# Retention's running states: tile products, masked by VectorE and summed over tiles by GpSimd

## The chip, the cores and the metric

One core of one Trainium2 chip runs the whole program. The time is device microseconds (us) of one execution. The profile is of one further execution, taken with the hardware profiler. TensorE's clock has two levels here, 1.2 and 2.4 GHz; the profile gives the mean granted share of the full one (0.50 is 1.2 GHz throughout, 1.00 is 2.4 GHz throughout).

## The reference, cut to what matters

The program is an audio tower: it selects tokens, runs a retention layer, a mixture of experts, a cross attention and a second mixture. The change lies in the retention layer, over 8 batches of 512 tokens, 4 heads of 32:

```python
q_f = jax.nn.elu(q) + 1.0
k_f = jax.nn.elu(k) + 1.0
kv_input = jnp.einsum('blhd,blhe->blhde', k_f, v_f) * gate[..., None, None] * dt[None, None, :, None, None]
z_input = k_f * dt[None, None, :, None]
df = jnp.exp(cld)[..., None]
kv_states = jnp.cumsum(kv_input / safe_z[..., None], axis=1) * df[..., None]
z_states = jnp.cumsum(z_input / safe_z, axis=1) * df
out_num = jnp.einsum('blhd,blhde->blhe', q_f, kv_states)
den = jnp.clip(jnp.sum(q_f * z_states, axis=-1, keepdims=True), 1e-05, None)
out = rmsnorm((out_num / den).reshape(B, L, D), mem_w)
return out @ Wp * gate_val
```

The sums over earlier tokens (`cumsum`) are split by tiles of 128 tokens. Within a tile a masked score matrix does them; what came from earlier tiles of the batch is carried by a state of 128 x 132 (128 rows of k, 4 heads of 32 values and one column of ones), one for each of the first three tiles.

## The kernel before, in words

All engines run lists written out by hand, in order, and meet only through semaphores. `retention` has two blocks. The second one, which the change touches, turns rows into features, scores, states and outputs. Its unit is a half: two tiles of a batch, so 16 halves `p`, and every engine runs a loop over `k` with the stages of a half spread over several `k`. Even `k` also carries the work of a whole batch.

For half `p` and batch `b = p // 2` the stages are these.

- SyncE loads the values and gates of batch `b` (`retain_vg`, 512 KB, L783) into one of two places. From the third batch on it waits until `gr_ready` shows that GpSimd has read the gates of batch `b - 2` (L781).
- VectorE rotates and scales the batch (`rotate`, L898 to L903, even `k`), ScalarE makes the exponential, and VectorE scales the values (L911, which waits for the load) and finishes the features (L914, both `finish_features`, odd `k`). GpSimd makes the swapped halves for the rotation (`swap_halves`, L796 and L797).
- TensorE transposes the features (`turn_tiles`, L990), and makes the scores (`score`, L1001). VectorE masks them (`mask`, L942).
- Once per batch, at even `k`, TensorE makes the states (`outer_sums`, L1014): for each of tiles 0 to 2 it sums the products of that tile and all earlier ones in `psW`, 1 + 2 + 3 = 6 matmuls. VectorE masks the result by head into `states` (`keep_states`, L950), which releases `states_ready`.
- TensorE adds scores times values and queries times states (`add_up`, L1029 and L1031; it waits for `states_ready`). VectorE divides (`divide`, L922 to L934). TensorE transposes (`turn_o`, L1042) and projects (`project`, L1051), with a copy by ScalarE between (L852).
- GpSimd turns the root mean square of half `p` into scaled gates (`scale_gate`, L803, L171, L811, which releases `gr_ready`). VectorE multiplies the projection by these (`finish`, L957, which waits for `gr_ready` and the projection), and GpSimd adds the result to the rows (`add_rows`, L816).

At one even `k` VectorE's list is: `finish(k-4)`, `rotate(k/2)`, `divide(k-3)`, `mask(k-2)`, `keep_states(k/2-1)`. At the odd `k` that follows, with that `k`: `finish(k-4)`, `finish_features`, `divide(k-3)`, `mask(k-2)`. GpSimd's list at an even `k` is `add_rows(k-4)`, `scale_gate(k-3)`, at an odd one `add_rows(k-4)`, `swap_halves`, `scale_gate(k-3)`.

Of the kernel before, what the change touches and what calls it, by code (L numbers as in the profile page):

```python
# [20 lines left out]
ALU = mybir.AluOpType  # L21
# [4 lines left out]
P = 128  # L26
B, S, D = 8, 4096, 128
# [4 lines left out]
TB = L // P  # L32
LAT, H0, DH0 = 64, 4, 32
V1 = DH0 + 1
# [444 lines left out]
def retention(nc, a, K):  # L479

    with ExitStack() as ctx:
        sb, _, sem = allocators(nc, ctx, "retention")
        qk = sb("qk", [P, G, 2 * D])
# [20 lines left out]
            "feature_steps", "swapped", "added", "rotated", "lowered", "exped"))  # L504
        features_ready, values_ready = sem("features_ready"), sem("values_ready")
        turned_ready, qkT_copied, scores_ready, probs_ready = sem("turned_ready"), sem("qkT_copied"), sem("scores_ready"), sem("probs_ready")
        outer_ready, states_ready, acc_ready, o_steps, o_done, ms_ready = (sem(n) for n in (
            "outer_ready", "states_ready", "acc_ready", "o_steps", "o_done", "ms_ready"))
        root_steps, gr_ready, oT_ready, oT_copied, y_ready, y_read, y_added = (sem(n) for n in (
# [235 lines left out]
        with ExitStack() as inner:  # L745
# [3 lines left out]
            values = sb2("values", [P, 2, TB, H0, V1])  # L749
# [5 lines left out]
            states = sb2("states", [P, TB - 1, H0 * V1])  # L755
# [19 lines left out]
            with nc.Block() as block:  # L775
# [9 lines left out]
                @block.gpsimd  # L785
                def _(pool):
                    hw = DH0 // 2

                    def swap_halves(b):

                        if b > 0:
                            pool.wait_ge(added, b)
                        x = rows_of(b).rearrange("p (g d) -> p g d", d=DH0)
                        s = swap[:].rearrange("p (g d) -> p g d", d=DH0)
                        table = turn_s[:].rearrange("p i j h d -> p (i j h) d")
                        pool.tensor_tensor(s[:, :, 0:hw], x[:, :, hw:DH0], table[:, :, 0:hw], ALU.mult).then_inc(swapped, 1)  # L796
                        pool.tensor_tensor(s[:, :, hw:DH0], x[:, :, 0:hw], table[:, :, hw:DH0], ALU.mult).then_inc(swapped, 1)  # L797

                    def scale_gate(p):

                        b, s = p // 2, p % 2
                        pool.wait_ge(ms_ready, 2 * (p + 1))
                        pool.tensor_scalar(root[:, s], ms[:, s], 1.0 / D, RMS_EPS, ALU.mult, ALU.add).then_inc(root_steps, 1)  # L803
                        pool.wait_ge(root_steps, 2 * p + 1)
                        inverse_root(pool, K, root[:, s], root[:, s]).then_inc(root_steps, 1)
                        pool.wait_ge(root_steps, 2 * p + 2)
                        pool.wait_ge(rows_in[b % 2], 16 * (b // 2 + 1))
                        if p > 1:

                            pool.wait_ge(y_added, p - 1)  # L810
                        pool.tensor_tensor(gr[:, s], vg[:, b % 2, 2 * s:2 * s + 2, D:2 * D], root[:, s, :, None].to_broadcast([P, 2, D]), ALU.mult).then_inc(gr_ready, 1)  # L811

                    def add_rows(p):
                        pool.wait_ge(y_read, p + 1)
                        rows = K.hidden[:, tile_of(p, 0):tile_of(p, 2), :]
                        pool.tensor_tensor(rows, rows, gr[:, p % 2], ALU.add).then_inc(y_added, 1)  # L816

                    swap_halves(0)
                    for k in range(HALVES + 4):
                        if 0 <= k - 4:  # L820
                            add_rows(k - 4)
                        if k % 2 == 1 and (k + 1) // 2 < B:
                            swap_halves((k + 1) // 2)
                        if 0 <= k - 3 < HALVES:
                            scale_gate(k - 3)
# [43 lines left out]
                def _(dve):  # L869
# [75 lines left out]
                    def keep_states(b):  # L945
                        dve.wait_ge(outer_ready, b + 1)
                        if b > 0:

                            dve.wait_ge(acc_ready, 2 * b)
                        dve.tensor_tensor(states[:], psW[:, 0:(TB - 1) * H0 * V1].rearrange("p (c n) -> p c n", c=TB - 1),  # L950
                                          K.const("headblock")[:, None, :].to_broadcast([P, TB - 1, H0 * V1]), ALU.mult).then_inc(states_ready, 1)

                    def finish(p):

# [27 lines left out]
                def _(pe):  # L982
# [22 lines left out]
                    def outer_sums(b):  # L1005

                        s = b % 2
                        pe.wait_ge(values_ready, b + 1)
                        if b > 0:

                            pe.wait_ge(states_ready, b)
                        for c in range(TB - 1):
                            for i in range(c + 1):
                                mm = pe.matmul(psW[:, c * H0 * V1:(c + 1) * H0 * V1], qk[:, b * TB + i, D:2 * D],  # L1014
                                               values[:, s, i].rearrange("p h e -> p (h e)"), start=(i == 0), stop=(i == c), skip_group_check=True)
                        mm.then_inc(outer_ready, 1)

                    def add_up(p):
# [1007 lines left out]
```

## Time and profile before

| what | value |
|---|---|
| median of 3 runs | 2566.67 us (2566.52 to 2570.68) |
| profiled execution, its own time | 2565.7 us |
| span of the profiled execution, first to last instruction | 2563.9 us |
| mean granted clock of TensorE over the span | 0.906 |
| the second retention block | about 194 to 350 us of the span |
| L1014, the 6 products of a batch | 96 records of 128x132 in the trace, 21.0 us in all |
| L950, masking of the states | 8 of 128x396, 0.560 us each |
| load of values and gates (L783), issue to landing | 3.3 / 3.4 / 4.5 us (least, median, most) |

Busy times overlap between engines and say little of what bounds a stage. In the block of interest, the timeline of an engine gives each instruction's start and duration, and in brackets how long the engine had sat idle before it and what ended that. A wait put down to "issue" is one whose releaser the trace does not name. A matmul in 32 bits leaves two records; neighbours of one line are merged in the timelines, so that "x12" are the 6 matmuls of a batch.

### The profile page before, as it was taken

To read this page: it belongs to the slowest core of one execution; us is meant where nothing else is said; L and a number is where in the kernel's file an instruction comes from. 1 tells how busy PE (TensorE), PEld (TensorE's weight loads), DVE (VectorE), ACT (ScalarE), POOL (GpSimd) and SP (SyncE) were. 2 spreads that over 40 slices of the span, in tenths; PEclk is the share of its full clock that TensorE was granted. 3 is DMA by queue.
4 is the path that set the end of the run, shared out by engine and by line. 5 is a ranking of instruction groups with operands and counts; after the bars stand their busy time and mean duration, and the time that the engine had idled before them with its cause. 6 is when DMAs were issued, how large, how long until landed. Compare 5 with 4: busy or idle time off the path is not lost. (4 is left out here: it accounts for less than half of the span.)

```text
span 2563.9 us, 52063 instructions
## 1 busy us (share of the span) xinstructions
PE 2198.0 (86%) x14633; PEld 1720.5 (67%) x14634; DVE 2013.9 (79%) x3286; ACT 1737.3 (68%) x4879; POOL 1449.3 (57%) x1420
## 2 busy tenths in 40 slices
PE   4466876738999999999999999999999999667873
PEld 3345765636777777777776777776777777556762
DVE  6967753047999999999998999998999999565554
ACT  2253213527888888888887888887888888135552
POOL 3634434644666666666665666665666666325552
PEclk9776667968999999999999999999999999769987
DMA  7421040112222222222221222222222222411114
GB/s 248 120 75 41 25 116 28 43 46 62 71 61 62 62 69 65 64 61 62 68 68 51 68 68 62 62 61 62 63 61 71 66 62 53 112 31 39 39 37 115
DMA packets 144034, 173.13 MB, mean 68 GB/s; under 512 B 31536, under 2 KB 98224, under 8 KB 141872
## 3 DMA queue, kind: packets, MB, share of 16 engines
q1 hardware_dynamic: 125520, 150.15, 21.6%
q0 software_dynamic: 8192, 16.87, 2.6%
q10 hardware_dynamic: 10208, 4.66, 0.7%
q8 instruction: 64, 1.05, 0.2%
q14 instruction: 50, 0.41, 0.1%
HBM read 53.07 MB, written 17.87 MB: 28 GB/s over the span
## 5 line engine op out<-in xcount | busy, mean ns | idle before, releaser
L1948 POOL TENSOR_TENSOR attend_weights<-attend_weights,attend_scales 128x512 f32<-128x512 f32 x1024 | 1037.1, 1045 | 574.8 <-DVE attend_scales L1865 574.8
L1843 DVE TENSOR_REDUCE attend_maxima<-attend_psL 128x16 fp32r<-128x1024 f32 x512 | 624.4, 1219 | 100.2 <-PE attend_psL L1758 100.2
L1859 DVE TENSOR_REDUCE attend_sums<-attend_weights 128x16 f32<-128x1024 f32 x512 | 618.7, 1208 | 0.1
L1911 ACT ACTIVATE attend_turned<-attend_psT 128x512 f32<-128x512 f32 x1024 | 555.1, 596 | 8.3 <-PE attend_psT L1777 7.6
L1777 PE MATMUL attend_psT<-consts,attend_weights 128*128 128x128 f32 x4096 | 532.2, 273 | 0.8 <-POOL attend_weights L1948 0.8
L1777 PEld LDWEIGHTS attend_psT<-consts,attend_weights 128*128 128x128 f32 x4096 | 478.9, 140 | 66.5 <-POOL attend_weights L1948 1.3
L1791 PE MATMUL attend_psA<-attend_turned,attend_value_ring 128*64 128x256 f32 x4096 | 498.8, 386 | 0.8 <-ACT attend_turned L1911 0.8
L1904 ACT ACTIVATE attend_weights<-attend_psL,attend_maxima 128x64 f32<-128x64 f32 x2048 | 448.1, 330 | 53.2 <-DVE attend_maxima L1843 53.2
L1757 PE MATMUL attend_psL<-attend_key_ring,attend_q_high 128*128 128x512 f32 x1024 | 431.9, 422 | 12.3 <-issue 10.7
L1758 PE MATMUL attend_psL<-attend_key_ring,attend_q_low 128*128 128x512 f32 x1024 | 405.4, 396 | 0.0
L1791 PEld LDWEIGHTS attend_psA<-attend_turned,attend_value_ring 128*64 128x64 f32 x4096 | 271.6, 136 | 154.7 <-issue 43.7
L1896 ACT ACTIVATE attend_weights<-attend_psL 128x512 f32<-128x512 f32 x512 | 313.8, 613 | 8.9 <-PE attend_psL L1767 8.9
L1899 ACT ACTIVATE attend_weights<-attend_weights 128x512 f32<-128x512 f32 x256 | 162.4, 634 | 134.6 <-DVE attend_weights L1853 130.0
L1767 PE MATMUL attend_psL<-attend_maxima,cross_ident_r 128*128 128x512 f32 x512 | 221.8, 433 | 5.8 <-DVE attend_maxima L1843 5.8
L1757 PEld LDWEIGHTS attend_psL<-attend_key_ring,attend_q_high 128*128 128x128 f32 x1024 | 194.7, 190 | 41.5 <-issue 15.2
L1758 PEld LDWEIGHTS attend_psL<-attend_key_ring,attend_q_low 128*128 128x128 f32 x1024 | 195.3, 191 | 33.7 <-issue 3.8
L1853 DVE TENSOR_TENSOR attend_weights<-attend_psL,attend_maxima 128x512 f32<-128x512 f32 x256 | 177.1, 692 | 30.1
L1767 PEld LDWEIGHTS attend_psL<-attend_maxima,cross_ident_r 128*128 128x128 f32 x512 | 96.3, 188 | 116.4 <-DVE attend_maxima L1843 98.6
L1351 POOL DMA_INDIRECT moe2mix_rows<-normed,moe_source x72 | 69.7, 969 | 137.4 <-DVE moe2mix_result L1500 65.4
L1435 ACT ACTIVATE moe2mix_hidT<-moe2mix_psH,moe_b 128x128 f32<-128x128 f32 x288 | 82.1, 371 | 52.6 <-remote 28.5
L1479 DVE TENSOR_TENSOR moe1mix_result<-moe1mix_psY,moe_b 128x128 f32<-128x128 f32 x40 | 11.6, 292 | 114.0 <-PE moe1mix_psY L1389 87.0
L1379 PE MATMUL moe2mix_psH<-moe2mix_rowsT,moe2mix_w_tile 128*128 128x128 f32 x576 | 89.4, 303 | 10.0 <-ACT moe2mix_w_tile L1426 8.1
(322 smaller groups left out, 2551.4 us busy)
## 6 DMA issues: line engine op xcount, KB each, us to landing
attend_key_ring<-keys SPq DMA_DIRECT2D x512, 128.0 KB, 2.2
attend_value_ring<-values SPq DMA_DIRECT2D x128, 256.0 KB, 2.5
select_xbuf<-in_x_dram SPq DMA_DIRECT2D x16, 1024.0 KB, 6.1
select_emb<-L_attn_video_embeds_dram ACTq DMA_DIRECT2D x16, 256.0 KB, 4.6
values_gates<-project_vg SPq DMA_DIRECT2D x8, 512.0 KB, 2.6
retain_vg<-values_gates SPq DMA_DIRECT2D x8, 512.0 KB, 3.4
moe2back_back<-result SPq DMA_DIRECT2D x8, 512.0 KB, 7.2
normed<-moe2route_normed SPq DMA_DIRECT2D x4, 520.0 KB, 9.4
```

The costliest lines, as they stand in the source:

```text
L1757: pe.matmul(psL[:, j, :], q_high[p][h][:, tile], key_ring[:, k // 2, h, :], start=True, stop=False, skip_group_check=True)
L1758: pe.matmul(psL[:, j, :], q_low[p][h][:, tile], key_ring[:, k // 2, h, :], start=False, stop=(SHIFTED_BY[j] != "TensorE"), skip_group_chec ...
L1767: pe.matmul(videos(psL[:, j, :]), ident_r[:], maxima[:, j, :, None].to_broadcast([P, VC, FR]), start=False, stop=True, skip_group_check=Tr ...
L1777: mm = pe.matmul(psT[:, j % 2, k * P:(k + 1) * P], weights[:, 4 * parity + j, k * P:(k + 1) * P], ident, is_transpose=True, start=(k == 0) ...
L1791: mm = pe.matmul(psA[head_rows(h), r * 2 * P:(r + 1) * 2 * P], value_ring[:, slot, h, t, :], turned[:, parity, t, h].rearrange("p t l -> p ...
L1843: dve.tensor_reduce(maxima[:, both, :].rearrange("p j v -> p (j v)"), psL[:, both, :].rearrange("p j (v f) -> p (j v) f", f=FR), X, ALU.ma ...
L1853: dve.tensor_tensor(videos(weights[:, 4 * parity + j, :]), videos(psL[:, j, :]), maxima[:, j, :, None].bitcast(F32).to_broadcast([P, VC, F ...
L1859: dve.tensor_reduce(sums[:, both, :].rearrange("p j v -> p (j v)"), weights[:, both, :].rearrange("p j (v f) -> p (j v) f", f=FR), X, ALU. ...
L1896: act.activation(into, psL[:, j, :], ACT.Exp).then_inc(exped, 1)
L1904: ins = act.activation(into[:, video], psL[:, j, video], ACT.Exp, bias=maxima[:, j, v:v + 1].bitcast(F32))
L1911: act.activation(turned[:, parity, :, h, t, :], psT[:, j % 2, :].rearrange("p (k q) -> p k q", k=SUB), ACT.Copy).then_inc(turned_copied, 1)
L1948: pool.tensor_tensor(w, w, scales[:, s, :, None].to_broadcast([P, VC, FR]), ALU.mult).then_inc(normalised, 1)
```

## The change

TensorE no longer sums: `outer_sums` makes one product for each of tiles 0 to 2, 3 matmuls in place of 6. VectorE masks the three products as before, but releases a new semaphore, `blocks_kept`. GpSimd then adds product 0 to product 1 and the result to product 2 (`add_states`, two additions of 128x132, the second waits for the first through `blocks_added`), and releases `states_ready`. In GpSimd's list `add_states(k/2-1)` stands first at each even `k` from 2 on.

```diff
--- before.py
+++ after.py
@@ -504,6 +504,7 @@
             "feature_steps", "swapped", "added", "rotated", "lowered", "exped"))
         features_ready, values_ready = sem("features_ready"), sem("values_ready")
         turned_ready, qkT_copied, scores_ready, probs_ready = sem("turned_ready"), sem("qkT_copied"), sem("scores_ready"), sem("probs_ready")
+        blocks_kept, blocks_added = sem("blocks_kept"), sem("blocks_added")
         outer_ready, states_ready, acc_ready, o_steps, o_done, ms_ready = (sem(n) for n in (
             "outer_ready", "states_ready", "acc_ready", "o_steps", "o_done", "ms_ready"))
         root_steps, gr_ready, oT_ready, oT_copied, y_ready, y_read, y_added = (sem(n) for n in (
@@ -815,8 +816,19 @@
                         rows = K.hidden[:, tile_of(p, 0):tile_of(p, 2), :]
                         pool.tensor_tensor(rows, rows, gr[:, p % 2], ALU.add).then_inc(y_added, 1)
 
+                    def add_states(b):
+                        pool.wait_ge(blocks_kept, b + 1)
+                        for c in range(1, TB - 1):
+                            ins = pool.tensor_tensor(states[:, c, :], states[:, c, :], states[:, c - 1, :], ALU.add)
+                            if c < TB - 2:
+                                ins.then_inc(blocks_added, 1)
+                                pool.wait_ge(blocks_added, (b * (TB - 3)) + c)
+                        ins.then_inc(states_ready, 1)
+
                     swap_halves(0)
                     for k in range(HALVES + 4):
+                        if k >= 2 and k % 2 == 0 and k // 2 - 1 < B:
+                            add_states(k // 2 - 1)
                         if 0 <= k - 4:
                             add_rows(k - 4)
                         if k % 2 == 1 and (k + 1) // 2 < B:
@@ -948,7 +960,7 @@
 
                             dve.wait_ge(acc_ready, 2 * b)
                         dve.tensor_tensor(states[:], psW[:, 0:(TB - 1) * H0 * V1].rearrange("p (c n) -> p c n", c=TB - 1),
-                                          K.const("headblock")[:, None, :].to_broadcast([P, TB - 1, H0 * V1]), ALU.mult).then_inc(states_ready, 1)
+                                          K.const("headblock")[:, None, :].to_broadcast([P, TB - 1, H0 * V1]), ALU.mult).then_inc(blocks_kept, 1)
 
                     def finish(p):
 
@@ -1009,10 +1021,9 @@
                         if b > 0:
 
                             pe.wait_ge(states_ready, b)
-                        for c in range(TB - 1):
-                            for i in range(c + 1):
-                                mm = pe.matmul(psW[:, c * H0 * V1:(c + 1) * H0 * V1], qk[:, b * TB + i, D:2 * D],
-                                               values[:, s, i].rearrange("p h e -> p (h e)"), start=(i == 0), stop=(i == c), skip_group_check=True)
+                        for i in range(TB - 1):
+                            mm = pe.matmul(psW[:, i * H0 * V1:(i + 1) * H0 * V1], qk[:, b * TB + i, D:2 * D],
+                                           values[:, s, i].rearrange("p h e -> p (h e)"), start=True, stop=True, skip_group_check=True)
                         mm.then_inc(outer_ready, 1)
 
                     def add_up(p):
```

Two places of the engines' lists show what moves. The first is GpSimd's, over an odd and an even `k` and the start of the next odd one, in the middle of the block (`retain_ms` are the sums of squares from `divide`, `retain_gr` the scaled gates, `hidden` the rows). Before:

```order
L803 TENSOR_SCALAR retain_root<-retain_ms 128x2 [waits retention_ms_ready]
L171 TENSOR_TENSOR retain_root<-retain_root,consts 128x2 [waits retention_root_steps]
L811 TENSOR_TENSOR retain_gr<-retain_vg,retain_root 128x256 [waits retention_y_added,retention_values_gates_in1,retention_root_steps]
L816 TENSOR_TENSOR hidden<-hidden,retain_gr 128x256 [waits retention_y_read]
L803 TENSOR_SCALAR retain_root<-retain_ms 128x2 [waits retention_ms_ready]
L171 TENSOR_TENSOR retain_root<-retain_root,consts 128x2 [waits retention_root_steps]
L811 TENSOR_TENSOR retain_gr<-retain_vg,retain_root 128x256 [waits retention_y_added,retention_values_gates_in1,retention_root_steps]
L816 TENSOR_TENSOR hidden<-hidden,retain_gr 128x256 [waits retention_y_read]
L796 TENSOR_TENSOR retain_swap<-retention_qk,retention_turn_s 128x32x16 [waits retention_added]
L797 TENSOR_TENSOR retain_swap<-retention_qk,retention_turn_s 128x32x16
```

With the change (lines are shifted: L803 is L804, L811 is L812, L816 is L817, L796 is L797):

```order
L804 TENSOR_SCALAR retain_root<-retain_ms 128x2 [waits retention_ms_ready]
L171 TENSOR_TENSOR retain_root<-retain_root,consts 128x2 [waits retention_root_steps]
L812 TENSOR_TENSOR retain_gr<-retain_vg,retain_root 128x256 [waits retention_y_added,retention_values_gates_in1,retention_root_steps]
L822 TENSOR_TENSOR retain_states<-retain_states 128x132 [waits retention_blocks_kept]
L822 TENSOR_TENSOR retain_states<-retain_states 128x132 [waits retention_blocks_added]
L817 TENSOR_TENSOR hidden<-hidden,retain_gr 128x256 [waits retention_y_read]
L804 TENSOR_SCALAR retain_root<-retain_ms 128x2 [waits retention_ms_ready]
L171 TENSOR_TENSOR retain_root<-retain_root,consts 128x2 [waits retention_root_steps]
L812 TENSOR_TENSOR retain_gr<-retain_vg,retain_root 128x256 [waits retention_y_added,retention_values_gates_in1,retention_root_steps]
L817 TENSOR_TENSOR hidden<-hidden,retain_gr 128x256 [waits retention_y_read]
L797 TENSOR_TENSOR retain_swap<-retention_qk,retention_turn_s 128x32x16 [waits retention_added]
L798 TENSOR_TENSOR retain_swap<-retention_qk,retention_turn_s 128x32x16
```

Ahead of the first `add_rows` and the `scale_gate` behind it there now stand two additions, the first of which waits for VectorE's masking of the same `k`.

The second is TensorE's, at the same even `k` (`retain_psW` are the products, `retain_psS` the scores, `retain_psA` the sums that `divide` takes). Before:

```order
L1029 MATMUL retain_psA<-retain_states,retain_qkT 128x132 [waits retention_o_done,retention_states_ready,retention_probs_ready]
L1031 MATMUL retain_psA<-retain_values,retain_probs 128x33 x4
L1029 MATMUL retain_psA<-retain_states,retain_qkT 128x132
L1031 MATMUL retain_psA<-retain_values,retain_probs 128x33 x4
L1014 MATMUL retain_psW<-retain_values,retention_qk 128x132 [waits retention_states_ready,retention_values_ready]
L1014 MATMUL retain_psW<-retain_values,retention_qk 128x132 x5
L1001 MATMUL retain_psS<-retain_qkT 128x128 [waits retention_probs_ready,retention_qkT_copied]
L1001 MATMUL retain_psS<-retain_qkT 128x128 x7
L1042 MATMUL retain_psO<-consts,retain_o 128x128 [waits retention_oT_copied,retention_y_read,retention_o_done]
```

With the change:

```order
L1040 MATMUL retain_psA<-retain_states,retain_qkT 128x132 [waits retention_o_done,retention_states_ready,retention_probs_ready]
L1042 MATMUL retain_psA<-retain_values,retain_probs 128x33 x4
L1040 MATMUL retain_psA<-retain_states,retain_qkT 128x132
L1042 MATMUL retain_psA<-retain_values,retain_probs 128x33 x4
L1025 MATMUL retain_psW<-retain_values,retention_qk 128x132 [waits retention_states_ready,retention_values_ready]
L1025 MATMUL retain_psW<-retain_values,retention_qk 128x132 x2
L1013 MATMUL retain_psS<-retain_qkT 128x128 [waits retention_probs_ready,retention_qkT_copied]
L1013 MATMUL retain_psS<-retain_qkT 128x128 x7
L1053 MATMUL retain_psO<-consts,retain_o 128x128 [waits retention_oT_copied,retention_y_read,retention_o_done]
```

The products between `add_up` and `score` go from 6 to 3; nothing else in TensorE's list moves. SyncE's list is the same, and its load still waits for `gr_ready`.

## Rows read from the trace of the kernel before

**Rows 1.** Busy time by engine, 210 to 350 us; last: clock, DMA share, GB/s.

```profile
210.00:350.00 140.00, 119.23 (x816) 107.35 (x814) 97.62 (x187) 30.28 (x46) 60.21 (x75) 0.67 0.07 23
```

**Rows 2.** Waits, 205 to 355 us: engine, line, releaser: total us, times, longest.

```profile
DVE retain_probs L942 <- issue: 11.7, 5, 2.5
...
DVE retain_values L911 <- DMA retain_vg<-values_gates: 6.7, 5, 2.9
```

**Rows 3.** Waits of SyncE's queue, 195 to 350 us: total us, times, longest.

```profile
SPq L783 <- POOL retain_gr L811: 113.2, 6, 23.8
```

**Rows 4.** Timeline of VectorE: start, duration, line, operation [idle before].

```profile
232.87 0.56 DVE L950 TENSOR_TENSOR retain_states<-retain_psW,consts 128x396 f32<-128x396 f32 x1
...
234.37 0.75 DVE L911 TENSOR_TENSOR retain_values<-retain_vg,retain_gate 128x512 f32<-128x512 f32 x1 [0.61 <-DMA retain_vg<-values_gates]
235.04 2.29 DVE L914 SCALAR_TENSOR_TENSOR retention_qk<-retain_turn,retain_low 128x1024 f32<-128x1024 f32 x1
...
247.92 0.56 DVE L950 TENSOR_TENSOR retain_states<-retain_psW,consts 128x396 f32<-128x396 f32 x1
...
251.98 0.88 DVE L911 TENSOR_TENSOR retain_values<-retain_vg,retain_gate 128x512 f32<-128x512 f32 x1 [2.94 <-DMA retain_vg<-values_gates]
252.78 1.21 DVE L914 SCALAR_TENSOR_TENSOR retention_qk<-retain_turn,retain_low 128x1024 f32<-128x1024 f32 x1
...
267.22 0.56 DVE L950 TENSOR_TENSOR retain_states<-retain_psW,consts 128x396 f32<-128x396 f32 x1
...
269.47 1.23 DVE L911 TENSOR_TENSOR retain_values<-retain_vg,retain_gate 128x512 f32<-128x512 f32 x1 [1.36 <-DMA retain_vg<-values_gates]
...
286.34 0.56 DVE L950 TENSOR_TENSOR retain_states<-retain_psW,consts 128x396 f32<-128x396 f32 x1
...
287.95 1.25 DVE L911 TENSOR_TENSOR retain_values<-retain_vg,retain_gate 128x512 f32<-128x512 f32 x1
...
305.12 0.56 DVE L950 TENSOR_TENSOR retain_states<-retain_psW,consts 128x396 f32<-128x396 f32 x1
305.60 0.41 DVE L957 TENSOR_TENSOR retain_gr<-retain_psO,retain_gr 128x256 f32<-128x256 f32 x1
307.34 1.26 DVE L911 TENSOR_TENSOR retain_values<-retain_vg,retain_gate 128x512 f32<-128x512 f32 x1 [1.33 <-DMA retain_vg<-values_gates]
...
324.24 0.56 DVE L950 TENSOR_TENSOR retain_states<-retain_psW,consts 128x396 f32<-128x396 f32 x1
...
325.75 0.84 DVE L911 TENSOR_TENSOR retain_values<-retain_vg,retain_gate 128x512 f32<-128x512 f32 x1 [0.51 <-DMA retain_vg<-values_gates]
...
335.11 1.22 DVE L942 TENSOR_TENSOR retain_probs<-retain_psS,consts 128x1024 f32<-128x1024 f32 x1 [0.64 <-DVE retain_ms L934]
336.25 0.56 DVE L950 TENSOR_TENSOR retain_states<-retain_psW,consts 128x396 f32<-128x396 f32 x1
...
339.12 0.17 DVE L922 TENSOR_TENSOR retain_den<-retain_psA,retention_floor 128x8 f32<-128x8 f32 x1 [1.98 <-PE retain_psA L1031]
```

**Rows 5.** Timeline of TensorE, the sums of L1014 at two speeds.

```profile
300.21 2.99 PE L1014 MATMUL retain_psW<-retain_values,retention_qk 128*128 128x132 f32 x12
...
332.73 1.60 PE L1014 MATMUL retain_psW<-retain_values,retention_qk 128*128 128x132 f32 x12
```

**Rows 6.** Timeline of GpSimd, 251 to 307 us.

```profile
251.04 1.28 POOL L797 TENSOR_TENSOR retain_swap<-retention_qk,retention_turn_s 128x512 f32<-128x512 f32 x1
...
295.95 1.63 POOL L816 TENSOR_TENSOR hidden<-hidden,retain_gr 128x256 f32<-128x256 f32 x1 [0.69 <-DVE retain_gr L957]
302.25 0.19 POOL L803 TENSOR_SCALAR retain_root<-retain_ms 128x2 f32<-128x2 f32 x1 [4.66 <-DVE retain_ms L934]
302.53 0.71 POOL L171 TENSOR_TENSOR retain_root<-retain_root,consts 128x2 f32<-128x2 f32 x1
303.31 0.61 POOL L811 TENSOR_TENSOR retain_gr<-retain_vg,retain_root 128x256 f32<-128x256 f32 x1
306.09 0.73 POOL L816 TENSOR_TENSOR hidden<-hidden,retain_gr 128x256 f32<-128x256 f32 x1 [2.16 <-DVE retain_gr L957]
```

## The prediction

> **What bounds the kernel now.** The change lies in the second retention block, so I read that stage alone. The windows view comes first: between 210 and 350 us TensorE is busy 119.23 of 140.00 us, VectorE 97.62, GpSimd 60.21, at a granted clock of 0.67 [rows 1]. TensorE is the nearest to full, at a clock that is mostly the lower of its two levels, and GpSimd looks as if it had room. But no engine is full, so the waits come next. VectorE waits 11.7 us, in 5 places, ahead of L942, the mask of the scores, and 6.7 us, in 5 places, at L911 for the load of values and gates [rows 2]. SyncE's own waits then tell what holds that load back: six times it waited for L811, GpSimd's scaled gates [rows 3]. So the loop is a ring through all engines, and one link of it is: GpSimd's gates, load, L911. That link is already the last to arrive in five batches.
>
> The timeline of VectorE gives each batch a fixed point, the end of L950, here called K (start plus 0.56). I number batches from 0. For batches 1 to 6, K is 233.43, 248.48, 267.78, 286.90, 305.68 and 324.80 us, for batch 7 it is 336.81. L911 of the next batch starts 0.94, 3.50, 1.69, 1.05, 1.66 and 0.95 us behind K in these six, 9.79 us in all [rows 4]. It can, since the gates that release its load are done ahead of K or about then: L811 at 303.31 ends at 303.92, 1.76 us ahead of that batch's K, and L911 starts at 307.34, that is 3.42 us from gates to L911 [rows 4, 6].
>
> **The products.** Six matmuls become three. At the lower clock the six take 2.99 us, at the higher 1.60 [rows 5], so half of it, 1.5 or 0.8 us, goes. They stand directly ahead of the scores that L942 waits for. Five waits sum to 11.7 us with 2.5 the longest [rows 2], so none is under 1.7, and each can give back the whole 1.5 us of the lower clock: 7.5 us. In batch 7 L942 waited 0.64 [rows 4], less than 0.8, and gives all of it. **Gain: 8.1 us.** The masking keeps its form and its 0.56 us.
>
> **The additions and what they stand in front of.** In GpSimd's list the two additions come first at an even k, and they wait for K of that same k. Behind them are queued `add_rows` and then `scale_gate`, whose gates were done ahead of K and can't be any more. What runs from K to the gates is:
>
> - a step from one engine to the next: 0.09 us, as between the end of L803 and the start of L171 [rows 6];
> - two additions of 128x132. No row has that shape. On GpSimd 128x2 took 0.19 and 128x256 0.73 us [rows 6]; I take 0.46 by a straight line between, as the shape lies halfway, and keep 0.19 and 0.73 as ends. With a step between: 0.46 + 0.09 + 0.46 = 1.01 us;
> - `add_rows`, 0.73 us, the value of an undisturbed one, as VectorE stands still then [rows 6];
> - `scale_gate`, 302.25 to 303.92: 1.67 us [rows 6].
>
> Together 3.50 us. The load and its steps add the 3.42 us above, so L911 starts at K + 6.92 in six batches (the load of batches 2 to 7 waits for `gr_ready`; those of the first two don't). 6 x 6.92 = 41.52, less the 9.79 of before: **loss, 31.7 us.** VectorE can't go round it: its list has `finish` (which needs the same gates, K + 3.6) and then L911. TensorE goes on with `add_up` and the next scores, but then waits for `divide`, which stands behind L914 in VectorE's list. So the delay goes once around the ring.
>
> **What comes back.** VectorE's wait lets GpSimd's swap pass by. Where L911 waited 2.94 us, the swap's second half ended at 252.32 and L914, from 252.78, took 1.21 us; in four of the six batches the two overlapped and L914 took 2.29; L911 took 1.23 to 1.26 in three, 0.88 at 251.98 [rows 4, 6]. With the change `finish` ends at K + 3.6 + 0.4, `add_rows` at K + 4.8 and the swap, two times 1.28, at K + 7.4, ahead of L914 at K + 7.7. So 4 x 1.08 + 1.1 = **5.4 us back.**
>
> **Both ends.** In batch 0 nothing is queued behind the additions but the swap. The states come 1.1 us later behind K, and K comes earlier by about the product time saved: I put 0 there. At the end, `finish` behind batch 7's K ends at 336.81 + 3.6 + 0.4 = 340.8, and `divide`, which began at 339.12 [rows 4], follows it: **loss, 1.7 us.** From there to the block's end all hangs on `divide`.
>
> What GpSimd's contention may do at batch 0 is where a row and a rule meet. L816 took 0.73 us alone and 1.63 beginning beside a VectorE instruction [rows 6]. By the Trainium skill (SBUF — State Buffer, the section on its two separate sides) a VectorE operation with two SBUF inputs and a GpSimd one that reads SBUF exclude each other for a whole instruction, whichever is second. The two durations agree in direction. For batch 0, where VectorE goes on to L911 and L914 at once, that would hold the additions back by about 2.0 us (an estimate, 0.75 + 1.21 for these two undisturbed [rows 4]) and the sum would be 21.9 in place of 19.9; in the other batches VectorE stands still meanwhile, and the rule changes nothing.
>
> **Sum.** 31.7 - 8.1 - 5.4 + 1.7 = 19.9 us. The profiled execution took 2565.7 us, so 2585.6; the median of the runs is 1.0 above it, so **2586.6 us**. The blocks before and behind stand at barriers and keep their times.
>
> **Rivals.**
>
> - *The clock stays low all through.* TensorE now waits for `divide` in each batch, and in the stretches where the trace shows the higher clock it gave 15.05 and 12.01 us between two K [rows 4]. At the lower clock L911 to the next K took 15.80 us (251.98 to 267.78), 14.3 with the products halved; with 6.92 ahead, 21.2 per batch. Five intervals: 106.0 against 91.4 before, + 14.6; the sixth 21.2 against 12.0, + 9.2; first interval - 1.5, end + 1.7: + 24.0, 2590.7 us. By the Trainium skill (TensorE: Matmul & The Clock Gate, Part 1) half rate is the default and activity lifts it, which speaks for this one; the 0.67 of rows 1 shows that the block has been between the levels anyway.
> - *The clock stays high.* Then VectorE's list sets the pace: 234.37 to 248.48, 14.1 us, less 1.08 for L914 and some 0.1 more for L911, 13.1 [rows 4]; 20.0 per batch. 5 x 20.0 - 91.4 = + 8.6; the sixth 6.92 + 11.06 - 0.64 = 17.3, + 5.3; - 1.5 + 1.7: + 14.1, 2580.8 us. Fewer columns and longer gaps speak against it.
> - *Only `finish` is late, the load isn't.* L911 at K + 4.05: 6 x 4.05 - 9.8 = 14.5, nothing back from the swap, - 8.1 + 1.7: + 8.1, 2574.8 us. It needs a load that is requested earlier; the six waits for L811 [rows 3] speak against it.
> - *The other side: GpSimd isn't in the way and the products count.* If the gates came no later than now, as they would if the additions overtook nothing that the ring needs, 8.1 us would be left as gain: 2558.6 us. The point where it turns: the 19.9 us of loss over six batches are 3.3 each, so L911 would have to start at K + 3.6, and the load with its steps alone takes 3.42. GpSimd's 60.21 busy of 140.00 speaks for it, its order of work against.
> - *No change:* the same mechanism just at that point.
>
> **How the numbers follow.** 0.2%, 5.1 us, is about what a measurement of this kernel can tell from no change. Chances: the forecast 0.54, low clock 0.18, high clock 0.12, `finish` only 0.07, the gain 0.05, no change 0.04. Faster 0.05, same 0.04, slower 0.91. The range goes from 2576 (high clock, and additions of 0.19 us: 14 x 0.27 = 3.8 less, rounded out) to 2597 (low clock, additions of 0.73: 3.8 more, and 2.3 more if batch 0's two take the 1.63 of the disturbed L816). What it leaves out below holds 0.16.
>
> **What the changed profile would show.** Right: L783 still released by the gates, and VectorE's wait for the load at L911 grown from 6.7 us to some 17 (six times K + 4.0 to K + 6.9), with about 3.5 us of wait ahead of `finish` in each batch put down to GpSimd's gates; L911 near K + 6.9; distances between two K of 20 to 21.5 us; L942's waits down by 1.5 each; L914 at 1.2 us. Wrong: L911 near K + 4 or earlier, gates done ahead of K, additions that take well over 1 us each, or a block that ends no later than 350 us.

## The result, and the profile after

The change is slower: 2585.1 us, median of 10 runs, against 2566.0 for the kernel before on the same chip. The ratio is 1.0077, with a 95% interval of 1.0065 to 1.0089, that is 17 to 23 us. The forecast was 2586.6. The profiled execution took 2580.1 us, 14.4 more than the one shown of before; most single runs of either kernel lie within 5 or 6 us of their median, so one pair of profiles does not give the difference. One of the ten runs of before took 3636.8 us; the ratio is that of the others.

The windows view of the block, with the columns of [rows 1]:

```profile
210.00:365.00 155.00, 122.66 (x710) 109.58 (x706) 83.45 (x168) 28.89 (x43) 54.44 (x84) 0.52 0.07 21
```

Over 155 us VectorE is busy 83.45 where it was 97.62 over 140, and the granted clock is 0.52 in place of 0.67. The stage got longer with every engine busy for a smaller share of it, so it is waits that grew. The waits view of the block, beside [rows 2]:

```profile
DVE retain_gr L969 <- POOL retain_gr L812: 25.4, 7, 3.6
...
PE retain_psO L1053 <- DVE retain_o L939: 21.1, 7, 3.9
...
DVE retain_values L923 <- DMA retain_vg<-values_gates: 17.8, 6, 3.5
...
DVE retain_probs L954 <- issue: 6.0, 5, 1.2
...
PE retain_psA L1042 <- POOL retain_states L822: 3.2, 1, 3.2
```

Before, the first two of these were:

```profile
PE retain_psO L1042 <- DVE retain_o L927: 10.9, 8, 3.0
...
DVE retain_gr L957 <- POOL retain_gr L811: 1.8, 3, 0.6
```

Seven times `finish` (now L969) waits 3.6 us for GpSimd's gates, and in all six batches L923, which was L911, waits for the load: 17.8 us for 6.7 before. TensorE's waits for `divide` grew from 10.9 to 21.1. The five waits for the scores fell from 11.7 to 6.0, that is by 1.1 each, near the 1.3 that the three missing products take (2.99 us [rows 5] less 1.67, below). SyncE's load still waits six times for the gates, as in [rows 3]:

```profile
SPq L784 <- POOL retain_gr L812: 135.4, 6, 30.7
```

One batch in VectorE's timeline, beside [rows 4]. K, the end of the masking (now L962), is 317.15:

```profile
316.59 0.56 DVE L962 TENSOR_TENSOR retain_states<-retain_psW,consts 128x396 f32<-128x396 f32 x1
320.78 0.42 DVE L969 TENSOR_TENSOR retain_gr<-retain_psO,retain_gr 128x256 f32<-128x256 f32 x1 [3.63 <-POOL retain_gr L812]
324.00 1.02 DVE L923 TENSOR_TENSOR retain_values<-retain_vg,retain_gate 128x512 f32<-128x512 f32 x1 [2.80 <-DMA retain_vg<-values_gates]
324.94 1.21 DVE L926 SCALAR_TENSOR_TENSOR retention_qk<-retain_turn,retain_low 128x1024 f32<-128x1024 f32 x1
...
327.63 1.22 DVE L954 TENSOR_TENSOR retain_probs<-retain_psS,consts 128x1024 f32<-128x1024 f32 x1
...
337.13 1.23 DVE L954 TENSOR_TENSOR retain_probs<-retain_psS,consts 128x1024 f32<-128x1024 f32 x1 [1.20 <-issue]
338.27 0.56 DVE L962 TENSOR_TENSOR retain_states<-retain_psW,consts 128x396 f32<-128x396 f32 x1
```

`finish` starts at K + 3.63, L923 at K + 6.85, and the next K is 338.83, 21.68 later.

GpSimd's timeline of the same batch, beside [rows 6], with the additions of batch 0 ahead of it ("x2" are both additions):

```profile
212.78 2.24 POOL L822 TENSOR_TENSOR retain_states<-retain_states 128x132 f32<-128x132 f32 x2 [9.29 <-DVE retain_states L962]
...
317.23 1.00 POOL L822 TENSOR_TENSOR retain_states<-retain_states 128x132 f32<-128x132 f32 x2 [9.54 <-DVE retain_states L962]
318.19 0.73 POOL L817 TENSOR_TENSOR hidden<-hidden,retain_gr 128x256 f32<-128x256 f32 x1
319.00 0.19 POOL L804 TENSOR_SCALAR retain_root<-retain_ms 128x2 f32<-128x2 f32 x1
...
320.06 0.61 POOL L812 TENSOR_TENSOR retain_gr<-retain_vg,retain_root 128x256 f32<-128x256 f32 x1
...
321.97 1.27 POOL L797 TENSOR_TENSOR retain_swap<-retention_qk,retention_turn_s 128x512 f32<-128x512 f32 x1
323.20 1.27 POOL L798 TENSOR_TENSOR retain_swap<-retention_qk,retention_turn_s 128x512 f32<-128x512 f32 x1
```

The two additions take 1.00 us, `add_rows` 0.73, and the gates are done at 320.67, K + 3.52. The swap (L797, L798) is over at 324.47, and L926, the feature step, takes 1.21 us. In batch 0 the additions took 2.24 us: there VectorE goes on working beside them. TensorE's timeline of the same batch shows the gap ahead of `turn_o` (L1053), which waits for `divide`, and the three products:

```profile
322.30 1.24 PE L1013 MATMUL retain_psS<-retain_qkT 32*128 32x128 f32 x16
326.99 0.69 PE L1053 MATMUL retain_psO<-consts,retain_o 128*128 128x128 f32 x2 [3.45 <-DVE retain_o L939]
...
334.17 1.67 PE L1025 MATMUL retain_psW<-retain_values,retention_qk 128*128 128x132 f32 x6
```

They take 1.67 us, half a batch's six at the lower clock [rows 5] and a little more.

### The profile page after: what moved, and what is told of

Same layout as the page of the kernel before. It is cut to its first block and busy times, and to the rows that moved or that the text cites. A ratio compares the mean times of both kernels' runs of the same rounds, so it can differ in the third digit from the quotient of the medians.

```text
span 2578.2 us, 51983 instructions
## 1 busy us (share of the span) xinstructions
PE 2201.7 (85%) x14585; PEld 1721.1 (67%) x14586; DVE 2006.0 (78%) x3286; ACT 1735.7 (67%) x4879; POOL 1446.1 (56%) x1436
## 5 line engine op out<-in xcount | busy, mean ns | idle before, releaser
L1876 DVE RECIPROCAL attend_scales<-attend_sums 128x32 f32<-128x32 f32 x256 | 90.4, 353 | 8.9
## 6 DMA issues: line engine op xcount, KB each, us to landing
attend_key_ring<-keys SPq DMA_DIRECT2D x512, 128.0 KB, 2.2
```

## The experiments

K is the end of the masking in each, and lines are named in the text as in the kernel before (L911 for the values, L914 for the features), whatever their number in the run's own kernel; the block is measured from batch 0's K to batch 7's, a batch from K to K. "Attention" is the time from the first to the last start of one line of the cross attention, whose code is the same in all kernels. The kernel before was timed beside each on the same chip: about 2566 to 2568 us for the runs up to e7, about 2580 for e9 to e12, so for those the ratio counts.

| kernel | products | additions | load | ratio to before, interval | block us | clock | attention us |
|---|---|---|---|---|---|---|---|
| before | 6 | none | one | 1 | 120.5 | 0.67 | 1591.0 |
| e8, before again | 6 | none | one | | 126.7 | 0.62 | 1589.8 |
| the change | 3 | ahead of gates | one | 1.0077, 1.0065 to 1.0089 | 147.4 | 0.52 | 1582.4 |
| e1 | 3 | behind gates | one | 1.0001, 0.9988 to 1.0013 | 129.8 | 0.50 | 1582.3 |
| e2 | 3 | ahead | split | 1.0012, 1.0003 to 1.0022 | 134.4 | 0.51 | 1582.8 |
| e3 | 3 | wait only | one | 1.0036, 1.0025 to 1.0048 | 140.3 | 0.51 | 1581.3 |
| e4 | 3 | none | one | 0.9986, 0.9974 to 0.9998 | 122.9 | 0.57 | 1582.9 |
| e5, filler | 3 | ahead | one | 1.0022, 1.0012 to 1.0032 | 134.9 | 0.72 | 1583.1 |
| e6 | 3 | behind | split | 0.9990, 0.9980 to 1.0001 | 127.4 | 0.54 | 1584.5 |
| e7 | 6 | none | split | 0.9965, 0.9953 to 0.9978 | 113.0 | 0.73 | 1590.6 |
| e9 | 3, twice | ahead | one | 1.0138, 1.0124 to 1.0153 | 157.5 | 0.57 | 1591.2 |
| e10 | 3, twice | behind | split | 1.0025, 1.0014 to 1.0035 | 128.0 | 0.64 | 1590.9 |
| e11, e7 with nops | 6 | none | split | 0.9958, 0.9941 to 0.9975 | 110.5 | 0.74 | 1589.8 |
| e12 | 3 | none | split | 0.9957, 0.9940 to 0.9974 | 121.9 | 0.54 | 1584.5 |

**e1, the additions behind the gates.**

```diff
-                        if k >= 2 and k % 2 == 0 and k // 2 - 1 < B:
-                            add_states(k // 2 - 1)
                         if 0 <= k - 4:
                             add_rows(k - 4)
...
                             scale_gate(k - 3)
+                        if k >= 2 and k % 2 == 0 and k // 2 - 1 < B:
+                            add_states(k // 2 - 1)
```

> The change, with the additions moved in GpSimd's list from ahead of add_rows and scale_gate to behind them; nothing else. Theory (the additions' place in the list delays the gates and so the load): gates are done ahead of K again, L911 starts again 1 to 3.5 us behind K, the products' saving stays, so 2558 to 2563 us, below the kernel before. Rival 1 (the additions themselves, on a slow engine or in contention with VectorE, are the cost): they are still there, so it stays near 2580. Rival 2 (fewer products leave TensorE at the lower clock, and that is the cost): granted clock in the block stays near the 0.52 of the change, and the time above 2575.

2565.8 us. The place in the list is worth 19.3 us, 17.6 of them in the block between K of batch 1 and K of batch 7, and the ratio is back to 1.0001 with the additions still there. Rival 1 falls. L911 stands at K + 2.2 to 2.9 in the six batches. But the time expected, 2558 to 2563, was missed: the products gave nothing, and the clock was 0.50. The block, 129.8 us, is still 9 and 3 us longer than in the two profiles of before; that the ratio is 1 goes with the shorter cross attention. So the theory held for the loss and not for the gain, and rival 2 was not refuted.

**e2, the load cut in two.**

```diff
-                            sp.wait_ge(gr_ready, 2 * (b - 1))
                             sp.wait_ge(values_ready, b - 1)
-                        sp.dma_start(vg[:, b % 2].rearrange("p i d -> p (i d)"), rows_dram[b]).then_inc(rows_in[b % 2], 16)
+                        sp.dma_start(vg[:, b % 2, :, 0:D], own[:, :, 0:D]).then_inc(rows_in[b % 2], 16)
+                        if b > 1:
+                            sp.wait_ge(gr_ready, 2 * (b - 1))
+                        sp.dma_start(vg[:, b % 2, :, D:2 * D], own[:, :, D:2 * D]).then_inc(gates_in[b % 2], 16)
...
-                        pool.wait_ge(rows_in[b % 2], 16 * (b // 2 + 1))
+                        pool.wait_ge(gates_in[b % 2], 16 * (b // 2 + 1))
```

> The change, with the load cut in two: the values wait only for the values' last reader (VectorE), the gates still for GpSimd's gr_ready. Theory (of the delay of 6.9 us per batch, 3.4 is the load that starts at the gates, the rest the late finish): VectorE no longer waits at L911, L911 starts at about K + 4.1, finish at K + 3.6 as in the change; the time falls by about 6 x 2.8 = 17 us less what the swap's overlap with L914 costs again (about 5): 2570 to 2576 us. Rival (the load isn't on the path, only finish is): no change from 2585.

2569.6 us, 0.4 under the range. `finish` still starts at K + 3.6, L911 now at K + 4.0, and a batch takes 19.2 us in place of 21.7. The waits view still has `finish` behind the gates (here L972 and L815) and none for the load:

```profile
DVE retain_gr L972 <- POOL retain_gr L815: 28.4, 12, 3.6
```

So of the loss, the part that runs through the load is the larger one; the late `finish` is the rest.

**e3, the wait without the additions.**

```diff
                         pool.wait_ge(blocks_kept, b + 1)
-                        for c in range(1, TB - 1):
-                            ins = pool.tensor_tensor(states[:, c, :], states[:, c, :], states[:, c - 1, :], ALU.add)
...
-                        ins.then_inc(states_ready, 1)
+                        pool.nop().then_inc(states_ready, 1)
```

> The change, with the two additions left out: GpSimd still waits for blocks_kept at the same place and releases states_ready at once. The sums over tiles are left out of the computation. Theory (the wait in front of the gates is the cost): gates move from K + 3.5 to about K + 2.6, L911 to K + 5.9, so 7 batches gain about 1 us each: 2577 to 2580 us. Rival 1 (the additions are the cost): back to 2566 or, with the products' saving, 2558.

2576.4 us, 0.6 under the range: `finish` at K + 2.8, L911 at K + 5.9 to 6.1 in five of the six batches, 20.8 us a batch. The additions cost about 0.9 us in each batch by their length, the wait the rest: from K of batch 1 to K of batch 7 it leaves 14.5 of the 17.6 us that e1 took away. Batch 0 to batch 1 fell from 19.4 to 15.5 us, more than the other batches: there the additions themselves delay the states, in e1 as in the change.

**e4, the products alone.**

```diff
-                        for c in range(TB - 1):
-                            for i in range(c + 1):
-                                mm = pe.matmul(psW[:, c * H0 * V1:(c + 1) * H0 * V1], qk[:, b * TB + i, D:2 * D],
...
+                        for i in range(TB - 1):
+                            mm = pe.matmul(psW[:, i * H0 * V1:(i + 1) * H0 * V1], qk[:, b * TB + i, D:2 * D],
...
```

> The kernel before with three products in place of six, and no additions anywhere; the sums over tiles are left out of the computation. It measures the products by themselves. Theory: 8 us less than before, 2556 to 2560 us, with L942's waits shorter by 1.5 us each. Rival 2 (fewer products hold TensorE at the lower clock): the granted clock in the block falls from 0.67 towards 0.52, and the time is 2566 or more.

2563.3 us: 2.9 less, not 8. The block, 122.9 us, lies between the two profiles of before, and the cross attention took 8 us less, so nothing shows that the block gained at all. Both the theory and the rival missed the time; the clock of the rival came in part, 0.57. The waits view, as in [rows 2]:

```profile
DVE retain_values L911 <- DMA retain_vg<-values_gates: 10.2, 6, 2.9
...
DVE retain_probs L942 <- issue: 6.0, 5, 1.2
```

The waits for the scores fell by 5.7 us, and those for the load rose from 6.7 to 10.2. The load starts at the gates, which follow `divide`, and the products stand behind that in TensorE's list; while the load arrives last, an earlier K does not bring L911 forward. That is not the whole of it: with the load apart (e12, below) batches still took 18.0 us for the 18.4 of here, so the clock weighs more.

**e5, a filler in TensorE's gap.**

```diff
                     def turn_o(p):
+                        if p % 2 == 0 and p > 0:
+                            for n in range(10):
+                                pe.matmul(psW[:, 396:512], ident, K.const("causal")[:, 0:116], start=True, stop=True, skip_group_check=True)
                         pe.wait_ge(o_done, p + 1)
```

> The change, with ten matmuls of ident and causal rows, 128x116, into columns of psW that nobody reads, in each batch ahead of turn_o, where TensorE waits 3.4 us for VectorE; nothing else. The block ran at a granted clock of 0.52 in the change and every batch took 21.7 us but one, at the higher level, 19.6. Theory (the low clock adds some 1.5 to 2 us per batch to the waits): where the filler lifts the clock, batches go to about 20 us and the time to 2573 to 2577. Rival (the waits alone set the time, the clock doesn't matter): higher clock, same 2585. If the clock stays at 0.52, it tells only that filling this gap doesn't lift it, and the time is 2583 to 2588.

2572.0 us, 1.0 under the range, ratio 1.0022: more work on TensorE, 13 us less. The block's window, with the same columns as above, against that of the change over the same stretch, K to K:

```profile
213.48:348.39 134.91, 112.85 (x792) 102.83 (x792) 80.12 (x164) 26.29 (x41) 50.65 (x77) 0.72 0.08 24
```

```profile
212.70:360.12 147.42, 115.80 (x667) 103.56 (x668) 80.33 (x164) 26.71 (x41) 50.59 (x77) 0.52 0.07 22
```

The clock goes from 0.52 to 0.72, the batches from 21.7 to 19.6 us, while L911 stays at K + 6.8 to 7.2. The waits for the gates and the load are the same; what shrank is the stretch from L911 to the next K.

**e6, both mendings.** The edits of e1 and e2 together.

> Both mendings together: additions behind scale_gate, and the values loaded apart from the gates. With the additions behind, all batches took 18.4 us and VectorE waited for the load in each; products alone took 18.4 too. Theory (the ring divide, gates, load, L911, divide doesn't hold the products, so they gain nothing as long as the load closes it): with the load apart, L911 comes within 1.1 us of K, batches fall to about 17.3 us (TensorE busy 17.1 of 18.4 at the lower clock is then the bound), time 2557 to 2561 us. Rival (the lower clock after the products' removal eats their gain anyway): L911 earlier but batches still 18 us or more, time 2563 to 2567.

Ratio 0.9990; L911 at K + 0.4 to 0.9, batches of 18.0 to 18.2 us but the first (19.1) and the last (17.7), at 0.54. The theory's 17.3 was missed, the rival's place and time came.

**e7, the kernel before with the load cut in two.** The edit of e2 on the kernel before.

> The kernel before with the values loaded apart from the gates; six products, no additions by GpSimd. Theory: VectorE's 6.7 us of waits at L911 go, but at the lower clock TensorE with six products needs about 18.5 to 19 us per batch, so little is gained: 2562 to 2566 us. Rival (the load was the only bound): 6.7 us less, 2559.

2554.8 us. The medians differ by 12.8 us, the ratio of 0.9965 makes it 9 (6 to 12): faster than both kernels, and the fastest of those that compute the whole reference, beside e11. Both expectations were too high. L911 at K + 0.5 or earlier, batches of 14.7 to 16.8 us behind a first of 17.1. The window, K to K:

```profile
214.14:327.15 113.01, 99.21 (x714) 89.05 (x714) 89.05 (x166) 25.58 (x39) 55.77 (x65) 0.73 0.09 27
```

**e8, the kernel before again** (no edit), one further profile.

> The kernel before, once more, for a second profile of its block. In the first, the block ran at 0.67 with intervals between two K of 12.0 to 19.3 us, 120.5 us in all, and the cross attention took 8 us longer than in all other profiles. If that is usual, block about 121 us and a granted clock near 0.67 again; if the clock there is a matter of the single execution, another clock, and 128 us or more with 19 us per batch throughout.

The block took 126.7 us at 0.62, against 120.5 at 0.67: something between the two expectations. The two profiles of before differ by 6 us in this block, so a difference of that size between two single profiles says nothing.

**e9, each product twice, in the change.**

```diff
-                        for i in range(TB - 1):
+                        for i in 2 * list(range(TB - 1)):
```

> The change, with each of the three products made twice (the second overwrites the first), so that TensorE has six matmuls there as before; additions and waits as in the change. Theory (fewer matmuls leave the clock low, and the waits add to it): granted clock in the block above 0.6; the extra 0.8 to 1.5 us per batch are paid or outweighed, 2578 to 2588 us. Rival (the clock follows the gap ahead of turn_o, not the number of products): clock stays near 0.52 and the time rises by 7 times 1.5, to 2593 or more. Beside it: the cross attention took 1583 us in all profiles with three products and 1590 with six; if that hangs on the number of TensorE's instructions ahead of it, it goes back to 1590 here.

Ratio 1.0138, against 1.0077. The clock is 0.57, batches mostly 23.0 us: the rival came, near enough; the doubled products lifted the clock little from 0.52 while the gap was there, and each batch paid 1.3 us for them. The attention went to 1591.2 us.

**e10, each product twice, with both mendings.** The edit of e9 on e6.

> Additions behind scale_gate, values loaded apart, and each product made twice. With the products once, batches took 18.2 us at a granted clock of 0.54; the kernel before with the load apart took 16.7 at 0.73. Theory (the lower clock is what the missing three products cost): clock near 0.7, batches near 17 us, 2555 to 2562 us. Rival (GpSimd's additions cost it): batches stay at 18 us or rise to 19.6, 2563 to 2573 us.

Ratio 1.0025. The clock rose from 0.54 to 0.64 and batches came down to 17.2 us at best, but two took 18.6 and 19.2 and the first 20.8; the block is 128.0 us, like e6's. Neither side came clean: the clock is one part, and the additions may be another, since e7, with six matmuls and without them, takes 113.0.

**e11, e7 with 96 empty instructions of TensorE behind its last loop.**

```diff
+                    for n in range(96):
+                        pe.nop()
```

> The kernel before with the values loaded apart, and 96 empty instructions of TensorE at the end of the block. It asks whether the 8 us in the cross attention hang on where TensorE's code lies. Theory (code place): cross attention 1583 us in place of 1590, and 2546 to 2549 us. Rival (it hangs on something else): 1590 us again and 2554 to 2556.

Attention 1589.8 us, the ratio 0.9958, like e7's: the theory of the code's place falls, for instructions of this kind.

**e12, e7 with the products alone.** The edit of e4 on e7.

> The kernel before with the values loaded apart and three products in place of six, no additions; the sums over tiles are left out of the computation. It stands between two kernels that have the load apart: six products and no additions took 16.7 us per batch at a granted clock of 0.73, three products and additions behind the gates 18.2 at 0.54. Theory A (the missing products lower the clock, and that is what the 18.2 pays): about 18 us at 0.55, ratio to before 0.997 to 1.000 less what the cross attention gives back. Theory B (the additions, by making TensorE wait for the states, are what it pays): 15.5 to 16.5 us at 0.65 or more, ratio 0.990 to 0.994.

Ratio 0.9957. The window, K to K:

```profile
215.10:336.95 121.85, 112.23 (x667) 101.30 (x668) 86.36 (x164) 26.74 (x41) 56.37 (x66) 0.54 0.09 25
```

Batches of 18.0 us at 0.54 but a first of 17.1 and one of 14.8. No additions, no wait for the load, three products less, and the block is 121.9 us where e7's is 113.0 and e11's 110.5. Theory A came: fewer products cost the clock, and in this block that more than they save. The whole program took the same, 0.9957 against 0.9965 and 0.9958: the cross attention gives some 6 us back.

## Why the prediction was right, and where it was not

**The mechanism was right, and most of its sizes close.** The additions take GpSimd's first place, the gates wait for K, the load for the gates, L911 for the load. Predicted: additions with their step 1.01 us, measured 1.00; gates at K + 3.50, measured 3.53 in batch 1; `finish` at K + 3.6, measured 3.6; L911 at K + 6.92, measured 6.79 to 7.10 in five batches and 7.61 in one. Taking the order away (e1) takes 19.3 us back; cutting the load loose (e2) takes the larger part; the wait without the additions (e3) leaves 14.5 of 17.6 us in batches 1 to 7. L914 at 1.2 us behind a swap that is done came as said. The products' term was too large: L942's waits fell by some 1.1 each and not by 1.5, 5.7 us in the five where the sum had 7.5.

**The clock went the way of a rival.** The forecast kept the clock of the profile before. Five of seven batches took 21.3 to 22.1 us and two 19.4 to 19.6; the rival of the low clock had 21.2 for all six from batch 1 on. From batch 0's K to batch 7's the sum of the forecast had 18.2 us more (19.9 less the end's 1.7), that of this rival 22.3; measured were 26.9 against the one profile of before and 20.8 against the other. e5 shows that the clock is a cause and not a sign: with the waits as they were, lifting it gave 13 us back. By the Trainium skill (TensorE: Matmul & The Clock Gate, Part 1) half rate is the default and activity lifts it; e5 agrees, 0.52 to 0.72 with ten matmuls in the gap.

**The step at batch 0 failed.** The sum had 0 there. The additions took 2.24 us in place of 1.00, beside VectorE's L911 and L914, TensorE waited 3.2 us for the states, and batch 0 took 19.4 us where about 15.7 (17.16 less 1.5) was meant; without the additions (e3) it took 15.5. Of these 3.9 us some 2.3 are TensorE's longer wait for the states (3.2 us for 0.9); behind it the change ran at a granted clock of 0.50 in the first 15 us from K and e3 at 0.60. The rule that the prediction weighed, from the Trainium skill (SBUF — State Buffer, the section on its two separate sides), was taken to give about 2.0 us more for the additions: 1.24 were measured, so the rule pointed the right way and the row's value was the wrong one to take.

**The end failed in its cause.** The sum had 1.7 us there, because `divide` would follow a late `finish`. From batch 7's K to the last `finish` it is 16.3 us where it was 13.1, a loss of 3.2. But `divide` did not wait for `finish`. Its start in the change, where K is 360.12, and in e1, where `finish` is at K + 0.5 and K 344.66:

```profile
365.38 0.17 DVE L934 TENSOR_TENSOR retain_den<-retain_psA,retention_floor 128x8 f32<-128x8 f32 x1 [1.20 <-PE retain_psA L1042]
```

```profile
349.92 0.17 DVE L934 TENSOR_TENSOR retain_den<-retain_psA,retention_floor 128x8 f32<-128x8 f32 x1 [4.31 <-PE retain_psA L1042]
```

It is K + 5.26 in both, released by TensorE, and the end is 16.3 us in both; before it was K + 2.31 [rows 4]. TensorE's clock in the 13 us behind this K was 0.50 in both kernels and 0.65 before.

**What made the sum come out was partly luck.** The cross attention, whose code did not change, took 8.6 us less. The line of its second product in both kernels, as first and last start:

```profile
L1758 PE MATMUL attend_psL<-attend_key_ring,attend_q_low x1024: 387/393/628, 584.3 to 2175.3; 128*128 128x512 f32 x171
```

```profile
L1769 PE MATMUL attend_psL<-attend_key_ring,attend_q_low x1024: 387/393/632, 612.3 to 2194.7; 128*128 128x512 f32 x171
```

It is 1591.0 before and 1582.4 with the change. All six profiles of kernels with six matmuls in the products have 1589.8 to 1591.2 us, all eight with three have 1581.3 to 1584.5. The prediction held that the stages behind the block keep their time; that step missed, and it hid what the block lost beyond the forecast: the attention began 28.0 us later than in the profile of before (24.7 later than in e8), where the sum had 19.9. Behind the attention the profiled execution took another 5.1 us less than that of before, as much as it lies below its own median.

Some 6 of the 8 us lie in two waits of TensorE at the line of the attention's first product, which have no releaser in the trace. Before and with the change:

```profile
PE attend_psL L1757 <- issue: 10.7, 2, 5.4
```

```profile
PE attend_psL L1768 <- issue: 4.9, 2, 2.6
```

The six profiles with six products have 9.8 to 11.1 us there, the eight with three 4.6 to 5.1. The cause is open: ten more matmuls per batch elsewhere (e5) left the attention at 1583, empty instructions (e11) did nothing.

**One rival was wrongly priced.** "The other side", with the products' 8.1 us left as gain, did not come in e4, which has exactly that: it gains 2.9, with a block between those of the two profiles of before and a shorter cross attention. The rival took the shorter waits for the scores as time saved. In e4 they were met by longer waits for the load, which starts at the gates and not at K, and by the lower clock; e12, with the load apart and still 18.0 us a batch, shows that the clock is the larger of the two. In the change the wait for K stands in the ring, so there an earlier K counts; that was argued and not measured apart.

## What to carry to other kernels

An instruction that is put first in an engine's list brings its wait to everything behind it: ask what stood there, when it was done before, and which transfer hangs on it. Before paying for a shorter stretch of an engine, find the ring (the chain of waits that leads back to its own start) that closes last and see if the stretch lies in it; here cutting one load in two, so that the values no longer wait for the reader of the gates (e7), gave some 9 us without touching the products. And taking work from TensorE in a stage where its clock moves between the levels can cost more than the work.

## What the runs showed of the hardware that was not expected

Fewer matmuls made the same stage slower: three products against six, with no additions and the load out of the way, took most batches from 16.7 to 18.0 us as the granted clock fell from 0.73 to 0.54 (e7, e12; e11, again with six, had 0.74). Ten useless matmuls in a gap of 3.4 us gave 13 us (e5); six products in place of three, ahead of the scores, gave none and cost some 16 (e9). And a stage that starts some 235 us behind the block, with the same code, takes some 8 us more with six matmuls in the products than with three, in all 14 profiles, for a reason that stays open.
